# Unrolling the image loop, fewer lumps of segment sums, and a moved gate product in a token-to-expert layer

**Trace summary.** One profiled execution on the slowest core, in us unless ns is written; L12 is line 12 of the kernel. 1 busy time (PEld: TensorE's weight loads), 2 busy tenths in 40 slices (PEclk: granted clock), 3 DMA queues, 4 the chain that ended last, 5 costly groups with the idle time before them and its releaser, 6 DMA issues.

```text
span 7169.1 us, 206618 instructions
## 1 busy us (share of the span) xinstructions
PE 6495.8 (91%) x62762; PEld 5245.6 (73%) x62762; DVE 6009.1 (84%) x14883; ACT 5518.0 (77%) x16385; POOL 2946.2 (41%) x5791
## 2 busy tenths in 40 slices
PE   6999999999999999999999999999999999999997
PEld 4777777777777777777777777777777777777775
DVE  7888888888888888888888888888888888888885
ACT  5887777777777877777778777777777777777773
POOL 4444444434443444344444444444444444434441
PEclk9999999999999999999999999999999999999999
DMA  4333233323332333233323332333233323333330
GB/s 104 81 85 86 75 78 86 84 75 80 83 86 76 79 86 83 76 80 84 84 76 81 86 81 76 83 83 83 76 82 87 79 76 85 84 80 78 82 87 7
DMA packets 394751, 573.69 MB, mean 80 GB/s; under 512 B 261027, under 2 KB 338202, under 8 KB 338203
## 3 DMA queue, kind: packets, MB, share of 16 engines
q1 hardware_dynamic: 393499, 558.28, 29.8%
HBM read 487.62 MB, written 70.40 MB: 78 GB/s over the span
## 4 chain that ended last, share of the span: by engine, by line
PE 50%; DVE 17%; ACT 16%; issue 14%; DVEq 1%; SPq 0%; ACTq 0%; POOL 0%; DMA 0%; POOLq 0%
ACT onehot L452 15%; PE psum L961 12%; PE psum L323 12%; DVE negmx L404 10%; PE psum L324 9%; PE psum L335 7%; PE psum L796 3%; DVE onehot L408 1%; PE psum L814 1%; PE psum L813 1%; DVE h L869 1%; ACT expx L778 1%; DVE qk L783 1%; PE psum L812 1%; PE psum L797 1%
## 5 line engine op out<-in xcount | busy, mean ns | idle before, releaser
L452 ACT ACTIVATE onehot<-psum,negmx 128x196 bf16<-128x196 f32 x14592 | 5122.3, 464 | 1261.6 <-DVE negmx L404 1175.9
L404 DVE TENSOR_REDUCE negmx<-psum 128x2 f32<-128x392 f32 (+1 forms) x8320 | 4325.3, 552 | 774.7 <-PE psum L324 757.4
L323 PE MATMUL psum<-wA,patches 128*128 128x196 bf16 x16384 | 3387.0, 262 | 430.9 <-ACT onehot L452 384.6
L324 PE MATMUL psum<-wB,patches 128*128 128x196 bf16 x16384 | 3228.8, 252 | 0.0
L323 PEld LDWEIGHTS psum<-wA,patches 128*128 128x128 bf16 x16384 | 2502.7, 153 | 876.1 <-ACT onehot L452 598.4
L324 PEld LDWEIGHTS psum<-wB,patches 128*128 128x128 bf16 x16384 | 2564.2, 157 | 171.4 <-issue 169.9
L961 PE MATMUL psum<-wff,xT 128*98 128x384 f32 x4096 | 1527.3, 496 | 81.9 <-DVE mixb L979 74.1
L986 POOL TENSOR_TENSOR outb<-mixa,mixb 98x192 f32<-98x192 f32 x256 | 201.7, 788 | 2360.0 <-DVE mixb L979 2354.1
L961 PEld LDWEIGHTS psum<-wff,xT 128*98 128x98 f32 x4096 | 597.3, 166 | 462.4 <-issue 327.9
L335 PE MATMUL psum<-onehot,fs 128*32 128x196 bf16 x16384 | 793.3, 300 | 0.8 <-ACT onehot L452 0.8
L335 PEld LDWEIGHTS psum<-onehot,fs 128*32 128x32 bf16 x16384 | 600.8, 225 | 124.3 <-ACT onehot L452 1.3
(11 more groups left out here) (165 smaller groups left out, 6048.7 us busy)
## 6 DMA issues: line engine op xcount, KB each, us to landing
patches<-planes_pad SPq DMA_DIRECT2D x4608, 97.5 KB
planes_pad<-xs SPq DMA_DIRECT2D x128, 292.5 KB, 5.1
xin<-in_x SPq DMA_DIRECT2D x128, 192.0 KB, 2.5
out<-outb SPq DMA_DIRECT2D x128, 147.0 KB
planes_pad<-xs SPq DMA_DIRECT2D x128, 97.5 KB, 5.5
wff<-in_expert_wT SPq DMA_DIRECT2D x2, 576.0 KB
wqk<-in_Wq SPq DMA_DIRECT2D x1, 192.0 KB
wqk<-in_Wk SPq DMA_DIRECT2D x1, 192.0 KB
```

Source lines behind the costliest of these rows:

```text
L323: pe.matmul(out, tap_rows[par][:, :, w], wA[:, :], start=True, stop=False, skip_group_check=True)
L324: mm = pe.matmul(out, tap_rows[par][:, :, w], wB[:, :], start=False, stop=True, skip_group_check=True)
L404: dve.tensor_reduce(negmx[:, k % RING, 0:m], src, AX.X, ALU.max, negate=True).then_inc(max_ready, 1)
L452: hot = act.activation(onehot[:, k % RING, t], logits[k % SLOTS][:, t * S:(t + 1) * S], ACT.Exp, bias=negmx[:, k % RING, t:t + 1])
```

**Timings so far.**

- time, median of three runs: 7172.44 us (7172.21 to 7187.85)
- profiled execution, its own time: 7170.85 us
- its span: 7169.1 us
- TensorE busy: 6495.8 us (91%)
- VectorE busy: 6009.1 us (84%)
- ScalarE busy: 5518.0 us (77%)
- GpSimd busy: 2946.2 us (41%)
- granted TensorE clock, mean: 0.979
- one-hots on ScalarE, L452: 5122.3 us
- maxima on VectorE, L404: 4325.3 us
- segment sums on TensorE, L335: 793.3 us

**Task.**

```python
logits = conv3x3(img, conv_w) + conv_b            # 196 channels
labels = argmax(logits, axis=1)
masks  = labels == arange(196)
attn   = softmax over the pixels of masked score
h = (pooled @ embed_w + embed_b) * present        # 196 x 192
q, k = elu(ln(h) @ Wq) + 1, elu(ln(h) @ Wk) + 1   # causal linear attention, 4 heads
h = h + (num / den) @ Wo * sigmoid(ln(h) @ Wg)
h = h + sum over top 2 of 8 experts: w_e * (ln(h) @ expert_w[e].T + expert_b[e])
```

**Change tried.** The loop is gone: all 132 rounds are written out one behind the other. The sums of an image go in five lumps of thirteen groups (26 products, the last 24) in place of eight lumps of eight groups and one of one group. The ring of one-hots and maxima has 26 places in place of 13, and a place is counted on across images. The first gate product on TensorE goes from group 22 to 24, the second from 29 to 30; the expert pair at group 30 goes to 31 and the one at 35 to 36, and some steps of ScalarE and VectorE move by one or two groups. The last step of the attention quotient on VectorE is written as another instruction with the same result.

```diff
-RING = 13
-assert NG % SLOTS == 0 and NG % RING == 0
+RING = 26
+assert NG % SLOTS == 0
+def ring(b, k):
+    return (b * NG + k) % RING
...
-BATCH = 8
-PE_AT = dict(t2=0, t3=2, total=5, t1=7, top=10, router=18, qk=(12, 16), out=(22, 29), h=31, scores=(34, 39, 42, 45),
-             sums=(53, 54, 55, 56), experts=(20, 25, 30, 35, 40, 46, 51, 56), prep=(12, 22, 34))
-ACT_AT = dict(ct2=2, xt=5, ct1=11, router=23, elu=(14, 19), gate=(25, 31), e=26, scores=(38, 41, 45, 49))
-DVE_AT = dict(copy=2, keep=9, pmax=6, negm=16, router1=22, router2=24, elu=(18, 24), gated=(29, 34), h1=36,
-              aggregate=42, y=61, mix=(26, 27, 31, 32, 35, 36, 40, 41, 46, 47, 51, 52, 56, 57, 62, 63), prep=(8, 16,
+BATCH = 13
+assert RING >= BATCH + SLOTS
+PE_AT = dict(t2=0, t3=2, total=7, t1=7, top=11, router=18, qk=(12, 16), out=(24, 30), h=32, scores=(35, 39, 42, 45),
+             sums=(53, 54, 55, 56), experts=(20, 25, 31, 36, 41, 46, 51, 56), prep=(12, 22, 34))
+ACT_AT = dict(ct2=2, xt=5, ct1=11, router=23, elu=(14, 19), gate=(27, 32), e=26, scores=(38, 41, 45, 49))
+DVE_AT = dict(copy=4, keep=10, pmax=6, negm=16, router1=22, router2=24, elu=(18, 24), gated=(30, 35), h1=37,
+              aggregate=42, y=61, mix=(26, 27, 30, 31, 36, 37, 41, 42, 46, 47, 51, 52, 56, 57, 61, 62), prep=(8, 16,
...
-            mm = pe.matmul(acc[32 * q:32 * q + 32, 0:S], fs[:, par, :, w], onehot[:, k % RING, t],
+            mm = pe.matmul(acc[32 * q:32 * q + 32, 0:S], fs[:, par, :, w], onehot[:, ring(b, k), t],
...
-        dve.tensor_tensor(out, num[:, :, :, 0:4], rden[:, :, :].unsqueeze(3).to_broadcast([SC, 2, HEADS, 4]),
-                          ALU.mult).then_inc(sm["y_ready"], 1)
+        dve.scalar_tensor_tensor(out=out, in0=num[:, :, :, 0:4], scalar=1.0,
+                                 in1=rden[:, :, :].unsqueeze(3).to_broadcast([SC, 2, HEADS, 4]),
+                                 op0=ALU.mult, op1=ALU.mult).then_inc(sm["y_ready"], 1)
...
-            head = min(6, B)
-            for r in range(head):
+            for r in range(B + 4):
                 at(r)
-            if B - 2 > head:
-                with eng.Fori(head // 2, B // 2 - 1) as i:
-                    for par in range(2):
-                        one_round(eng, i, par, None, [True] * 5, True, True)
-            for r in range(max(head, B - 2), B + 4):
-                at(r)
```

More of the change, by code:

```diff
@@ L403, in dve_group @@
         src = logits[k % SLOTS][:, 0:m * S].rearrange("p (t s) -> p t s", t=m)
-        dve.tensor_reduce(negmx[:, k % RING, 0:m], src, AX.X, ALU.max, negate=True).then_inc(max_ready, 1)
+        dve.tensor_reduce(negmx[:, ring(b, k), 0:m], src, AX.X, ALU.max, negate=True).then_inc(max_ready, 1)
         if k and by_dve(k - 1):
@@ L408, in dve_group @@
             dve.scalar_tensor_tensor(
-                out=onehot[:, (k - 1) % RING, 0:m], in0=logits[(k - 1) % SLOTS][:, 0:m * S].rearrange("p (t s) -> p t s", t=m),
-                scalar=-1.0, in1=negmx[:, (k - 1) % RING, 0:m].unsqueeze(2).to_broadcast([P, m, S]),
+                out=onehot[:, ring(b, k - 1), 0:m], in0=logits[(k - 1) % SLOTS][:, 0:m * S].rearrange("p (t s) -> p t s", t=m),
+                scalar=-1.0, in1=negmx[:, ring(b, k - 1), 0:m].unsqueeze(2).to_broadcast([P, m, S]),
                 op0=ALU.mult, op1=ALU.is_equal).then_inc(hot_dve, 1)
@@ L451, in act_group @@
         for t in range(GROUPS[k]):
-            hot = act.activation(onehot[:, k % RING, t], logits[k % SLOTS][:, t * S:(t + 1) * S],
-                                 ACT.Exp, bias=negmx[:, k % RING, t:t + 1])
+            hot = act.activation(onehot[:, ring(b, k), t], logits[k % SLOTS][:, t * S:(t + 1) * S],
+                                 ACT.Exp, bias=negmx[:, ring(b, k), t:t + 1])
         hot.then_inc(hot_act, 1)
```

**Estimate beforehand.** TensorE was taken to set the pace in a steady round, with VectorE and ScalarE mostly waiting for it. 7172 - 175 (loop) - 100 (gate product) - 70 (lumps) = 6827 us; predicted 6825 us, range 6730 to 6920.

**After the run.** Change in run time: -4.8%.

The kernel takes 6834.65 us (median of 4 runs, 6825.6 to 6843.14) against 7173.89 us before (4 runs); the ratio is 0.9523, with a 95% interval of 0.9505 to 0.954. The profiled execution has 6843.14 us and a span of 6841.3 us. The forecast was 6825 us, range 6730 to 6920.

A forecast was written before the change was run, and what follows sets the result against it.

The forecast's parts named there:

- The loop's end: At the loop's branch: each pass costs about 2.92 us, 60 passes give 175 us on the path; the surest term.
- all engines held up: At the loop's branch: one pass costs about 2.92 us, during which every engine is held up.
- The gate product: TensorE's 124 waits for the second ELU, 124.2 us: two groups later the ELU is nearly done, saving 80 to 120 us.
- Lumps: Segment sums on TensorE: nine lumps become five, 1.1 us a round, at most 140 us, of which about 70 us kept.
- waits for one-hots: TensorE's waits for ScalarE and VectorE, 384.6 us before, will take back part of what fewer lumps save.
- The moved expert pairs: Expert products on TensorE: the moved expert pair, like the copy and other small moves, is booked at nothing.
- The way to the other side: Instruction fetch: straight-line program, 30 times as long, stalls above 4.5 us a round; 5.5 us gives about 7300 us; slower 0.03.

**Why the total was right and its parts were not.**

The forecast of 6825 us lay 10 us from the 6834.65 us measured, and that closeness is luck: of its three terms, 175 us for the loop, 100 us for the gate product and 70 us for the lumps, the first was too small, the second was empty and the third too large, and the moved expert pairs, booked at nothing, are needed for the rest.

**The loop's end: right cause, sized too small.** The main cause of the outcome is the loop: with the loop written out and nothing else changed the kernel took 6935.38 us, 240 us of the whole 339 us. The forecast took 2.92 us a loop end from one round of 56.12 us. Over the whole trace before, the 59 rounds that cross a loop end take 55.85 to 57.97 us, 56.91 us on average, and the others 53.18 us: 3.73 us each, 220 us in all. The one round that was read is among the shortest. About 12 of the remaining 20 us are the loop's body, whose rounds take 0.1 us longer than written-out ones (53.20 against 53.10 us on average, with 20 rounds a pass); the rest is no more than the runs differ among themselves. That it is the ends and not the body that cost was shown by keeping the loop with 20 rounds a pass in place of two: 6968.12 us, five long rounds in place of 59.

A loop end costs in two ways. VectorE, ScalarE and TensorE stop (1.87, 2.26 and 2.50 us idle at the one looked at closely; TensorE 2.49 to 3.26 us over the trace, 2.85 us on average). Then TensorE's granted clock, 1.00 up to the pause, falls to 0.5, the lower of its two levels (1.2 GHz): behind 57 of the 58 loop ends between 400 and 6800 us, for 4.3 us on average. The mean granted clock of the profiled execution was 0.979 with the loop, 0.997 with it written out. How the 3.73 us divide between pause and clock was not measured.

The forecast had all engines held up. They are not, and which are tells where the pause comes from. With two rounds a pass, GpSimd and SyncE go through 179 and 99 instructions in a pass, and their next register step starts 0.27 and 0.30 us behind the branch. VectorE and ScalarE, with 434 and 397 instructions, need 2.85 and 2.54 us, and TensorE, with about 2150, 3.94 us. With 20 rounds a pass GpSimd and SyncE have 1754 and 963 instructions, and then they stop as well, for 2.61 and 2.58 us. GpSimd and SyncE do the same work in both kernels; the length of the pass is what differs.

The Trainium skill, page "Advanced Engine Details and Errata", section "Control Flow Timing", gives about 51 ns for a branch and about 108 ns for a compare-and-branch. The compare-and-branch of this loop lasts 40 to 63 ns on four engines (on TensorE its record spans the pause), a loop end costs about 3.7 us; the measurement decides, and the branch alone can't be its price. Each jump back also loads instructions anew: the two instruction queues moved 10.32 + 5.10 = 15.42 MB with 59 jumps and 8.93 + 4.78 = 13.71 MB with five, 1.71 MB more for 54 jumps, about 32 KB each. In the trace before, 48 KB of instruction packets start between 2.5 us ahead of TensorE's pause and its end, at each of the 58 loop ends; in an equal stretch 20 us earlier it is 19 KB on average. The same page, section "ISA Cache", says that an engine holds only two lines of 256 instructions, with more room on TensorE. The trace agrees in so far as passes of 99 and 179 instructions don't pause; those of 397 and 434 do, though they would go into two such lines. The pause is most likely the time of the loading that goes with it; no run varied the loading by itself.

**The gate product: wrong, nothing instead of 80 to 120 us.** The step of the forecast was: TensorE waits 124 us for the second ELU (the step of VectorE that the gate product needs), so a later place saves that. The wait did fall, to 50.8 us, but with this product alone put back into the kernel after, the time was 6836.34 us against 6834.65 us. With the product at its new place TensorE waits 247.2 us for one-hots, with it at the old place 174.5 us; the two waits together are 298.0 and 308.5 us. TensorE is only five groups ahead of ScalarE in its slots, so the time that it doesn't spend waiting for the ELU it spends waiting for the slot.

**Lumps: sized right for the sums themselves, too large at the end.** Forecast were 140 us less on TensorE and 70 us at the end. The sums went from 792.6 to 630.7 us busy, 162 us, but with lumps alone in the written-out kernel the time fell by 42 us, from 6935.38 to 6893.41 us. The forecast said that waits for one-hots would take a part back. That is not what the traces show: these waits fell a little, from 209.8 to 198.5 us, while TensorE's busy time in all fell by only 58 us. Its instructions overlap (a product of the logits lasts 0.25 us and starts 0.08 us behind the one before it), so that short waits don't show as idle time; where the rest went stays open.

**The moved expert pairs: booked as nothing, and needed.** What the forecast left out is a third wait of TensorE, for the mixing steps of VectorE: 74.1 us before, 73.9 us with lumps alone in the written-out kernel, 12.9 us after. The kernel with lumps alone takes 59 us more than the one after, and putting back the first gate product gives none of it, so the other moves bring it. The wait that went is of that size, 61 us; that it is the cause was not tried by itself.

With the expert products and their mixing put back to their old groups and all else as after, the kernel took 6942.65 us, 108 us more than after and 49 us more than with all steps at their old places (6893.41 us). So the expert steps don't bring 108 us by themselves; they have to go with the chain gate product, gated product, h, scores, which the change put one or two groups later. Left where they were, they put one mixing step of VectorE more (about 0.33 us) between the gate product and the gated product and one more ahead of h, and the score product on TensorE, which needs h, starts 4.59 us behind the second gate product, not 3.90 us, in the round looked at. Over the span TensorE then waits 64.1 us for h, 126 times, where the kernel after waits 1.8 us. The rest of the 108 us was not located.

**The parts don't add up.** In the written-out kernel the lumps alone brought 42 us, the new places alone cost 28 us (6963.26 us), and both together brought 101 us. The forecast added its terms as if each stood alone. Why the new places cost with lumps of eight is open: two of them lie directly behind such a lump, but no run moved them one by one.

**The way to the other side**, a written-out program that is fetched worse than the loop, did not happen: its rounds are the shorter ones, 53.10 us on average, and the profile counts 173249 instructions where the loop's had 206618. The instruction queues moved 11.08 MB for it, 64 bytes for each instruction executed, and 75 bytes for each in the loop of two rounds, so that the loop saved no loading. The figures of this rival were off, too: the written-out program is about nine times as long as the kernel with the loop (132 rounds against 14), not 30 times, and a stall of 2.6 us a round, not 4.5 us, would eat the 345 us of the three terms; 5.5 us a round would give about 7550 us.

**What to carry to other kernels.**

A hardware loop around a pipelined body costs at each of its ends, on every engine whose pass is long (397 instructions and more here; 179 and fewer went on at once), and once more through TensorE's clock; read that from the spacing of one step over many rounds, not from one, and lengthen the pass or write it out. A wait on a busy engine is worth its time only if the next wait behind it doesn't grow: look how many slots ahead the engine is before booking it, and look through all its waits before booking a moved step at nothing. Steps that feed one another across two engines move as a group, and the order on the second engine (which small steps stand ahead of the one waited for) counts as much as the place on the first.

**What had not been expected of the hardware.**

A loop end stops some engines and not others: GpSimd went on after 0.27 us with 179 instructions a pass and after 2.61 us with 1754. The pause at a loop end, with about 32 KB of instructions loaded again, is followed by at least 3.1 us of TensorE at a granted clock of 0.51, though TensorE had been still for only 2.50 us and busy before. And the some 33,000 more instructions of the looped programs (206618 with two rounds a pass, 205862 with 20, 173249 written out) hardly cost: "issue" is 13% of the chain that ended last with 20 rounds a pass and 3% with the loop written out, and the rounds differ by 0.10 us in 53.
